# Expert stage of a hybrid kernel: blocks of 96 rows in place of 128, and a second layer with stationary weights

## The chip, the cores and the metric

The kernel runs on one core of a Trainium2 chip. The metric is the device time of one execution in microseconds; lower is better. The profile is one execution, seen by the hardware profiler.

## The reference, cut to what matters

The input is one image of 512 channels and 32 x 32 positions, 1024 tokens of 512 features after its first stages. Two decaying scans, two Mamba layers, a quantized linear layer and a third state-space layer come first and are not touched. The last stage is a mixture of experts:

```python
gate_probs = softmax(u @ gate_w.T)            # u: layer norm of t, [1024, 512]; 8 experts
top_v, top_i = top_k(gate_probs, 2)
for e in range(8):
    h = silu(u @ w1[e] + b1[e])               # w1[e]: [512, 2048]
    y = h @ w2[e] + b2[e]                     # w2[e]: [2048, 512]
    out = out + y * comb_w[..., e:e + 1]      # comb_w: top_v at the chosen experts, else 0
```

Each token is computed by its two experts alone: 2048 token rows over the 8 experts. The gate of the reference, evaluated on its inputs, gives the experts 266, 254, 233, 267, 261, 249, 260 and 258 rows.

## The kernel before, in words

Five stages follow each other (`stages` in `program`); each engine runs its own program, and semaphores order them. The change is in `stage_moe` alone (lines 1988 to 2425). A product in full precision is made of three with 16-bit factors: both operands are split in a high and a low half (`w_hi`, `w_lo`, `x_hi`, `x_lo`, `h_hi`, `h_lo`), and high x high, high x low and low x high are summed in PSUM. One "pair" below is one weight load (LDWEIGHTS) and its matmul.

Prelude (986 us and before in the profile): VectorE (DVE) normalises the tokens, TensorE (PE) computes the logits, DVE picks two experts a token and counts. Each expert's rows are laid in blocks of 128, so expert `e` has `nb[e] = ceil(rows / 128)` blocks, 3, 2, 2, 3, 3, 2, 3, 3 and 21 in all. `plan` holds for each block its expert and which of two sides of the weight buffers it uses. GpSimd (POOL) scatters a table `who` of token and weight for each slot of each block, in 16 indirect transfers (`tell`), and reads it back (L2399).

Blocks: PE runs `blocks` (L2044): a loop of LEAST = 16 iterations and a second loop, a second copy of the code, up to MOST = 23, in which an `If` skips the iterations past the total. In a block s, PE

- reads its expert and side from `plan` (L2354, L2355: two loads to a register), waits for the weights and for `x_lo`, and branches on the side (L2358) to one of two copies of `layer1`;
- layer 1 (L2349): the weights are stationary, the block's 128 rows are the moving operand: 16 groups of 128 hidden features x 4 x 3 = 192 pairs, each 128 columns wide;
- `turn(s + 1)` (L2336): four transposes of the next block's gathered rows `xg`;
- layer 2 (L2370): `h` is stationary and the weights move, 16 x 3 = 48 pairs, each 512 columns wide, into bank 5. The side is a register in the address.

Meanwhile ScalarE (ACT) and DVE walk `experts` (L2053), up to 8 blocks an expert, where blocks past the count are skipped. For each block DVE adds the bias (L2195), ACT applies Silu (L2275) and rounds to `h_hi` (L2277), DVE makes `h_lo` (L2202), four times; then ACT makes `x_hi` (L2244) and DVE `x_lo` (L2239) of the next block. In the first two blocks of an expert, `pieces` prepares the next expert's weights, 4 of 8 pieces in each: ACT rounds a piece of `raw` to `w_hi` (L2235), DVE makes `w_lo` (L2229), and SyncE (SP) loads the next 1 MB into the freed `raw` (L2075). At the end of a block DVE waits for layer 2 and writes `y`, bank 5 times the row's weight (L2217). POOL gathers the rows of block s + 2 (L2379), waits for `y` and adds it to the output by an indirect transfer (L2412).

Semaphores around the change: `y_mm` (layer 2 done) lets DVE read bank 5 and ACT overwrite `h_hi`; `y_ev` (`y` written) lets PE write bank 5 again (L2367) and POOL send; `wlo_done` counts pieces of weights; `turned` lets ACT make `x_hi`; `who_in` tells that the table has been read back.

Of the kernel before, what the change touches and what calls it, by code (L numbers as in the profile page):

```python
# [42 lines left out]
class Core:  # L43


    def __init__(self, nc, ctx, ins, out):
# [1941 lines left out]
def stage_moe(core, ps):  # L1988
# [30 lines left out]
    xg, x_hi, x_lo = sb("xg", [P, D]), sb("x_hi", [P, KD, P], F16), sb("x_lo", [P, KD, P], F16)  # L2019
    hb = sb("hb", [P, 2, EX_GB * P])  # L2020
    h_hi, h_lo = sb("h_hi", [P, EX_FG, EX_GB * P], F16), sb("h_lo", [P, EX_FG, EX_GB * P], F16)
    y = sb("y", [P, D])
# [80 lines left out]
    def dve(e):  # L2103
        own = Chain(e, dve_own)
        e.sem_inc(hlo_done, HLO0)
        e.sem_inc(y_ev, YEV0)
# [476 lines left out]
```

## Time and profile before

| | |
|---|---|
| Times of three runs | 1468.41, 1473.11, 1473.13 us, median 1473.11 |
| Span of the profiled execution | 1469.3 us (its own time with what lies around the span is not given apart) |
| PE busy over the span | 1237.3 us, 84% |
| Mean granted PE clock over the span | 0.91 of full speed |
| First expert matmul, last one | 986.05 us, 1454.86 us |
| Expert blocks | 21 |

How to read it: all times in the rows are from the start of the span. A matmul's duration runs through the pipeline, so the pace of PE is read from the starts of successive matmuls, not from their mean durations. PEclk is the clock that PE was granted, in parts of full speed: 1.00 is 2.4 GHz, 0.50 is 1.2 GHz. A name that ends in q is the sequencer of an engine, which takes the instructions in order, does waits, register work and branches itself, and passes the rest to the engine ahead of time.

### The profile page before, as it was taken

What the parts mean: (1) busy time and instruction counts of PE and PEld (TensorE: products, weight loads), DVE (VectorE), ACT (ScalarE), POOL (GpSimd) and SP (SyncE); (2) the same over time, 40 slices, a digit from 0 to 9 for tenths busy, and PEclk for the clock granted to TensorE, in tenths of its full rate; (3) what the DMA queues carried; (4) which work ended last, traced back from release to release, by engine and by line L of the source; (5) the groups of instructions that cost most, each with busy time, mean ns of one, the idle gap of its engine ahead of it and who ended that gap; (6) DMA issues with size and microseconds to landing.
All of it is one profiled execution on the core that took longest, in us unless ns stands there. A gap on an engine that the chain in (4) does not pass through costs nothing.

```text
span 1469.3 us, 33539 instructions
## 1 busy us (share of the span) xinstructions
PE 1237.3 (84%) x12366; PEld 848.8 (58%) x12367; DVE 1016.8 (69%) x1663; ACT 761.8 (52%) x1227; POOL 298.5 (20%) x363
## 2 busy tenths in 40 slices
PE   3735799998588999847489999768999999999996
PEld 2205576775466677423345555636677677767674
DVE  3668888888788888869567667475567755476432
ACT  2236577677666767622643424424466655375331
POOL 0121223332222333422000000034111111111111
PEclk9766999999899999979599999658999999999998
DMA  4043000003200000320220000328347564446111
GB/s 147 1 155 123 13 5 5 5 3 115 69 12 6 5 4 4 104 119 11 97 115 0 0 0 0 134 107 254 136 143 250 191 201 136 143 168 219 24 26 22
DMA packets 38129, 120.26 MB, mean 82 GB/s; under 512 B 9960, under 2 KB 14184, under 8 KB 28080
## 3 DMA queue, kind: packets, MB, share of 16 engines
q1 hardware_dynamic: 32416, 107.28, 20.3%
q0 software_dynamic: 5648, 12.13, 4.1%
q8 instruction: 39, 0.64, 0.2%
q14 instruction: 26, 0.21, 0.0%
HBM read 105.61 MB, written 12.76 MB: 81 GB/s over the span
## 4 chain that ended last, share of the span: by engine, by line
PE 47%; DVE 4%; ACT 2%; issue 2%; POOL 0%; POOLq 0%; DVEq 0%; ACTq 0%
PE banks L2349 16%; PE banks L2370 15%; PE banks L1880 7%; PE banks L1910 3%; PE banks L2319 1%; PE banks L2302 1%; PE banks L1936 1%; PE banks L2336 1%; PE banks L1949 1%; ACT ab_wi_hi L1749 1%; PE banks L2295 1%; PE banks L1959 1%; DVE f_qa L1418 0%; PE banks L1933 0%; ACT ab_un L1783 0%
## 5 line engine op out<-in xcount | busy, mean ns | idle before, releaser
L2349 PE MATMUL banks<-eb_x_hi,eb_w_hi 128*128 128x128 f16 x1344 | 228.7, 220 | 4.7 <-DVE eb_w_lo L2229 4.7
L2349 PE MATMUL banks<-eb_x_lo,eb_w_hi 128*128 128x128 f16 x1344 | 228.6, 220 | 0.0
L2349 PE MATMUL banks<-eb_x_hi,eb_w_lo 128*128 128x128 f16 x1344 | 228.6, 220 | 0.0
L1118 PE MATMUL banks<-mb_u_hi,mb_wi_hi 128*128 (+3 forms) x1088 | 190.7, 221 | 12.4 <-ACT mb_ca L845 10.7
L1118 PE MATMUL banks<-mb_u_hi,mb_wi_lo 128*128 (+3 forms) x1088 | 190.4, 221 | 0.0
L1118 PE MATMUL banks<-mb_u_lo,mb_wi_hi 128*128 (+3 forms) x1088 | 190.2, 221 | 0.0
L2229 DVE TENSOR_TENSOR eb_w_lo<-eb_raw,eb_w_hi 128x2048 f32 (+1 forms) x64 | 142.6, 2287 | 23.0 <-ACT eb_w_hi L2235 16.0
L647 DVE SCALAR_TENSOR_TENSOR mb_ca<-mb_xp,mb_par,mb_ca 128x128 f32<-128x128 f32 x384 | 149.5, 451 | 5.2 <-ACT mb_ca L845 3.4
L2349 PEld LDWEIGHTS banks<-eb_x_hi,eb_w_hi 128*128 128x128 f16 x1344 | 132.4, 99 | 7.4 <-issue 5.1
L2349 PEld LDWEIGHTS banks<-eb_x_lo,eb_w_hi 128*128 128x128 f16 x1344 | 132.4, 98 | 2.4
L2349 PEld LDWEIGHTS banks<-eb_x_hi,eb_w_lo 128*128 128x128 f16 x1344 | 132.4, 99 | 0.0
L2370 PE MATMUL banks<-eb_w_hi,eb_h_hi 128*128 x336 | 129.0, 384 | 0.0
L2370 PE MATMUL banks<-eb_w_lo,eb_h_hi 128*128 x336 | 128.8, 383 | 0.0
L2370 PE MATMUL banks<-eb_w_hi,eb_h_lo 128*128 x336 | 128.6, 383 | 0.0
L1118 PEld LDWEIGHTS banks<-mb_u_hi,mb_wi_hi 128*128 128x128 f16 (+1 forms) x1088 | 108.5, 100 | 24.1 <-issue 22.6
L2275 ACT ACT_TABLE_LOAD x21 | 26.9, 1283 | 181.8 <-DVE eb_hb L2195 181.8
L1118 PEld LDWEIGHTS banks<-mb_u_hi,mb_wi_lo 128*128 128x128 f16 (+1 forms) x1088 | 108.6, 100 | 7.2 <-issue 1.1
L696 DVE SCALAR_TENSOR_TENSOR mb_M<-mb_E,banks 128x512 f32<-128x512 f32 x128 | 83.5, 682 | 39.9 <-ACT mb_E L958 39.6
L2195 DVE TENSOR_TENSOR eb_hb<-banks,eb_b 128x512 f32<-128x512 f32 x84 | 57.1, 690 | 76.0 <-PE banks L2349 51.0
L1118 PEld LDWEIGHTS banks<-mb_u_lo,mb_wi_hi 128*128 128x128 f16 (+1 forms) x1088 | 108.6, 100 | 0.0
L2235 ACT CAST eb_w_hi<-eb_raw 128x2048 f32 x56 | 102.2, 1898 | 0.0
L958 ACT ACTIVATE mb_E<-banks 128x512 f32<-128x512 f32 x128 | 73.0, 596 | 34.8 <-PE banks L1189 26.5
(441 smaller groups left out, 2842.6 us busy)
## 6 DMA issues: line engine op xcount, KB each, us to landing
eb_raw<-e_w SPq DMA_DIRECT2D x64, 1024.0 KB, 6.0
mb_ring<-m_in_w SPq DMA_DIRECT2D x8, 1072.0 KB, 6.5
ab_raw<-a_in_w SPq DMA_DIRECT2D x4, 1154.0 KB, 9.0
mb_ring<-m_out_w SPq DMA_DIRECT2D x4, 1024.0 KB, 5.3
xcm<-x_cm SPq DMA_DIRECT2D x4, 512.0 KB, 5.1
t_res<-x_tm SPq DMA_DIRECT2D x1, 2048.0 KB, 8.9
t_kept<-t_res SPq DMA_DIRECT2D x8, 256.0 KB, 2.0
mb_wi_hi<-t_kept SPq DMA_DIRECT2D x1, 2048.0 KB, 9.2
```

Source lines behind the costliest of these rows:

```text
L647: x = e.scalar_tensor_tensor(out=ca[:, j, :], in0=xp[:, j, k:k + P], scalar=par[:, MB_CVW + 4 * j + k:MB_CVW + 4 * j + k + 1], in1=ca[:, j ...
L696: e.scalar_tensor_tensor(out=M[:, MB_HG * k:MB_HG * (k + 1), :], in0=E[:, 512 * (k % MB_ER):512 * (k % MB_ER + 1)].rearrange("p (h t) -> p ...
L958: e.activation(E[:, 512 * (k % MB_ER):512 * (k % MB_ER + 1)], ps[:, 3 + k % 2, :], ACT.Exp).then_inc(exped, 1)
L1118: x = e.matmul(ps[0:width, bank, n * P:(n + 1) * P], a[:, k, f:f + width], b[:, k, ds(i * P, P)], start=(k == 0 and m == 0), stop=(k == KD ...
L1880: x = e.matmul(out, a[:, k, ds(i * P, P)], b[:, k, col:col + width], start=(k == 0 and m == 0), stop=(k == KD - 1 and m == 2))
L1910: x = e.matmul(ps[:, 0, :], a[:, j * P:(j + 1) * P], b[:, j, :], start=(j == 0 and m == 0), stop=(j == JD - 1 and m == 2))
L2195: e.tensor_tensor(hb[:, j % 2, :].rearrange("p (c n) -> p c n", c=EX_GB), ps[:, j, :].rearrange("p (c n) -> p c n", c=EX_GB), b1[:, ds(x, ...
L2229: e.tensor_tensor(w_lo[:, side, n, :], raw[q], w_hi[:, side, n, :], ALU.subtract).then_inc(wlo_done, 1)
L2235: e.copy(w_hi[:, side, n, :], raw[q]).then_inc(whi_done, 1)
L2275: e.activation(hb[:, j % 2, :], hb[:, j % 2, :], ACT.Silu).then_inc(silu_done, 1)
L2349: o = e.matmul(ps[:, j, c * P:(c + 1) * P], a[:, side, k, f * P:(f + 1) * P], b[:, k, :], start=(k == 0 and m == 0), stop=(k == KD - 1 and ...
L2370: o = e.matmul(ps[:, 5, :], a[:, j, c * P:(c + 1) * P], b[:, ds(side, 1), KD + j, c * D:(c + 1) * D].rearrange("p o c -> p (o c)"), start= ...
```

## The change

Blocks have ROWS = 96 rows. The experts then need 3 blocks each, 24 in all; LEAST is 22, MOST 29, and the number of iterations that `experts` can take for one expert (BLOCKS) goes from 8 to 11. The table `who` starts one block later (a first block of slots belongs to nobody). Layer 1 keeps its 192 pairs, with 96 columns each. Layer 2 takes the weights as the stationary operand, as layer 1 does: 192 pairs of 96 columns in place of 48 of 512; it has two copies of its code, one a side, behind an `If` of its own. Its result is the transpose of what is sent, so ACT copies it from bank 5 to `yt`, PE turns it back (four transposes into bank 6) during the next block, between layer 1 and `turn`, and DVE weighs it then, ahead of its `pieces`. What was sent at the end of block s is sent in block s + 1, and a last `turn_back`, `weigh` and `send` stand behind the loops. POOL's order in a block stays gather, then send.

```diff
-BLOCKS = TOK // P
-FILLED = TOPK * TT + E + 1
-MOST = FILLED - 2
-LEAST = TOPK * TT
+ROWS = 96
+BLOCKS = -(-TOK // ROWS)
+MOST = (TOPK * TOK + E * (ROWS - 1)) // ROWS
+LEAST = -(-TOPK * TOK // ROWS)
+FILLED = MOST + 3
...
+        e.memset(yt[:], 0.0).then_inc(yt_done, 1)
...
@@ dve, block
             lower_x(e, s + 1)
+            weigh(s)
             pieces()
-            e.wait_ge(y_mm, s + 1 + YMM0)
+
+        def weigh(s):
+
+            e.wait_ge(yt_mm, s + 1)
             e.wait_ge(y_sent, s + YSENT0)
             e.wait_ge(who_in, 16)
             core.apart(e)
             e.tensor_copy(row[:], who[:, ds(s, 1), 0])
-            e.tensor_scalar(y[:], ps[:, 5, :], who[:, ds(s, 1), 1], None, ALU.mult).then_inc(y_ev, 1)
+            e.tensor_scalar(y[:], ps[0:ROWS, 6, :], who[:, ds(s, 1), 1], None, ALU.mult).then_inc(y_ev, 1)
...
@@ act, block
             upper_x(e, s + 1)
             pieces()
+            e.wait_ge(yt_mm, s + 1)
+            e.wait_ge(y_mm, s + 1 + YMM0)
+            core.apart(e)
+            e.copy(yt[:], ps[:, 5, 0:KD * ROWS]).then_inc(yt_done, 1)
...
@@ pe
+        def turn_back(s):
+
+            e.wait_ge(yt_done, s + 1)
+            e.wait_ge(y_ev, s + YEV0)
+            core.apart(e)
+            for k in range(KD):
+                x = e.transpose(ps[0:ROWS, 6, k * P:(k + 1) * P], yt[:, k * ROWS:(k + 1) * ROWS], core.ident[:])
+            x.then_inc(yt_mm, 1)
...
+        def layer2(s, side):
+
+            for j in range(EX_FG):
+                e.wait_ge(hlo_done, s * EX_FG + (j + 1 + HLO0))
+                if j == 0:
+                    e.wait_ge(yt_done, s + 1)
+                for c in range(EX_GB):
+                    for k in range(KD):
+                        for m, (a, b) in enumerate(((w_hi, h_hi), (w_lo, h_hi), (w_hi, h_lo))):
+                            o = e.matmul(ps[:, 5, k * ROWS:(k + 1) * ROWS],
+                                         a[:, side, KD + j, c * D + k * P:c * D + (k + 1) * P],
+                                         b[:, j, c * ROWS:(c + 1) * ROWS],
+                                         start=(j == 0 and c == 0 and k == 0 and m == 0),
+                                         stop=(j == EX_FG - 1 and c == EX_GB - 1 and k == KD - 1 and m == 2))
+            o.then_inc(y_mm, 1)
...
                 layer1(s, 1)
+            turn_back(s)
             turn(s + 1)
             e.wait_ge(wlo_done, x * EX_PIECES + EX_PIECES)
-            for j in range(EX_FG):
-                e.wait_ge(hlo_done, s * EX_FG + (j + 1 + HLO0))
-                if j == 0:
-                    e.wait_ge(y_ev, s + YEV0)
-                for c in range(EX_GB):
-                    for m, (a, b) in enumerate(((h_hi, w_hi), (h_hi, w_lo), (h_lo, w_hi))):
-                        o = e.matmul(ps[:, 5, :], a[:, j, c * P:(c + 1) * P],
-                                     b[:, ds(side, 1), KD + j, c * D:(c + 1) * D].rearrange("p o c -> p (o c)"),
-                                     start=(j == 0 and c == 0 and m == 0), stop=(j == EX_FG - 1 and c == EX_GB - 1 and m == 2))
-            o.then_inc(y_mm, 1)
+            with e.If(side < 1):
+                layer2(s, 0)
+            with e.Else():
+                layer2(s, 1)
 
         blocks(e, block)
+        turn_back(e.value_load(plan[0:1, 2 * E:2 * E + 1], min_val=LEAST, max_val=MOST))
@@ pool, behind the loops
         total = e.value_load(plan[0:1, 2 * E:2 * E + 1], min_val=LEAST, max_val=MOST)
-        e.wait_ge(y_out, total * 16)
+        send(total)
+        e.wait_ge(y_out, total * 16 + 16)
```

## Rows read from the trace of the kernel before

**Rows 1.** The page: busy time of each engine, and the chain that ended last.

```profile
PE 1237.3 (84%) x12366; PEld 848.8 (58%) x12367; DVE 1016.8 (69%) x1663; ACT 761.8 (52%) x1227; POOL 298.5 (20%) x363
...
PE banks L2349 16%; PE banks L2370 15%; PE banks L1880 7%; PE banks L1910 3%; PE banks L2319 1%; PE banks L2302 1%; PE banks L1936 1%; PE banks L2336 1%; PE banks L1949 1%; ACT ab_wi_hi L1749 1%; PE banks L2295 1%; PE banks L1959 1%; DVE f_qa L1418 0%; PE banks L1933 0%; ACT ab_un L1783 0%
```

**Rows 2.** Busy time by stretch: block 2, then blocks 2 to 19.

```profile
core 0: us, PE busy (x) PEld busy (x) DVE busy (x) ACT busy (x) POOL busy (x), PEclk, DMA share, GB/s
...
1041.43:1062.96 21.53, 21.53 (x246) 15.85 (x245) 9.44 (x13) 6.67 (x10) 3.08 (x3) 1.00 0.53 181
1041.43:1434.00 392.57, 390.04 (x4401) 286.44 (x4400) 229.02 (x248) 206.62 (x228) 56.84 (x54) 1.00 0.46 150
```

**Rows 3.** Timeline of PE at the borders of two blocks: start, duration, line.

```profile
1031.07 0.38 PE L2370 MATMUL banks<-eb_w_hi,eb_h_hi 128*128 x1
...
1041.22 0.38 PE L2370 MATMUL banks<-eb_w_hi,eb_h_lo 128*128 x1
1041.43 0.22 PE L2349 MATMUL banks<-eb_x_hi,eb_w_hi 128*128 128x128 f16 x1
...
1052.10 0.22 PE L2349 MATMUL banks<-eb_x_hi,eb_w_lo 128*128 128x128 f16 x1
1052.15 0.61 PE L2336 MATMUL banks<-ident,eb_xg 128*128 128x128 f32 x4
1052.60 0.38 PE L2370 MATMUL banks<-eb_w_hi,eb_h_hi 128*128 x1
```

**Rows 4.** Instructions of single lines in 1037 to 1053 us: ns min/median/max, first to last start.

```profile
L2047 PEldq ALU_OP  x1: 32/32/32, 1037.6 to 1037.6; - x1
...
L2344 PEldq FUSED_REGOPS  x1: 42/42/42, 1039.8 to 1039.8; - x1
...
L2358 PEldq COMPARE_BRANCH  x1: 172/172/172, 1051.2 to 1051.2; - x1
```

**Rows 5.** One line, L1109, 396 to 400 us: pairs with 32 columns.

```profile
L1109 PEld LDWEIGHTS banks<-mb_wi_hi,mb_u_hi x32: 95/95/96, 396.1 to 398.4; 128*128 128x128 f16 x32
L1109 PE MATMUL banks<-mb_wi_hi,mb_u_hi x32: 176/176/189, 396.1 to 398.5; 128*128 128x32 f16 x32
```

**Rows 6.** Costliest groups of 900 to 1470 us: DVE and ACT beside a block.

```profile
L2229 DVE TENSOR_TENSOR eb_w_lo<-eb_raw,eb_w_hi 128x2048 f32 (+1 forms) x64 | 142.6, 2287 | 23.0 <-ACT eb_w_hi L2235 16.0 <-ACT eb_w_hi L2252 7.0
...
L2202 DVE TENSOR_TENSOR eb_h_lo<-eb_hb,eb_h_hi 128x512 f16<-128x512 f32 x84 | 57.7, 687 | 44.2 <-ACT eb_h_hi L2277 44.1
...
L2275 ACT ACTIVATE eb_hb<-eb_hb 128x512 f32<-128x512 f32 x84 | 52.9, 630 | 31.9 <-DVE eb_hb L2195 31.4
```

**Rows 7.** The branch L2358: all of them, those of 1340 to 1360 us; code loads.

```profile
L2358 PEldq COMPARE_BRANCH  x32: 68/172/7712, 985.8 to 1432.0; - x32
...
L2358 PEldq COMPARE_BRANCH  x2: 81/1738/3394, 1341.5 to 1352.8; - x2
...
q8 instruction: 39, 0.64, 0.2%
```

**Rows 8.** Busy time by stretch, columns as in rows 2: the clock around idle time.

```profile
1354.00:1357.00 3.00, 0.52 (x3) 0.55 (x4) 1.98 (x3) 1.25 (x2) 0.00 (x0) 0.94 0.28 54
1357.00:1360.00 3.00, 3.00 (x9) 1.21 (x9) 0.69 (x1) 2.54 (x3) 1.19 (x2) 0.50 0.00 0
350.00:352.00 2.00, 0.86 (x3) 0.19 (x2) 1.93 (x3) 2.00 (x4) 0.00 (x0) 1.00 1.01 429
352.00:354.00 2.00, 0.72 (x3) 0.20 (x2) 2.00 (x4) 1.97 (x4) 0.79 (x1) 0.78 0.08 30
673.00:676.00 3.00, 1.37 (x9) 0.88 (x9) 2.97 (x6) 1.28 (x2) 1.26 (x1) 1.00 0.03 8
676.00:680.00 4.00, 2.55 (x13) 1.10 (x11) 3.83 (x9) 0.69 (x1) 1.26 (x1) 1.00 0.00 0
```

**Rows 9.** The end: the loop L2049 from 1451 us, then the timeline from 1454 us.

```profile
L2049 PEldq COMPARE_BRANCH  x3: 86/208/218, 1451.3 to 1452.8; - x3
...
1454.86 0.38 PE L2370 MATMUL banks<-eb_w_hi,eb_h_lo 128*128 x1
1455.60 0.15 DVE L2216 CAST eb_row<-eb_who 128x1 uint32 x1 [7.80 <-PE banks L2370]
1455.73 0.75 DVE L2217 TENSOR_SCALAR eb_y<-banks,eb_who 128x512 f32<-128x512 f32 x1
1457.32 1.59 POOL L2412 DMA_INDIRECT out<-eb_y,eb_row  x1 [9.23 <-DVE eb_y L2217]
```

**Rows 10.** Timeline of POOL at 1009 us: the table `who` is read back.

```profile
1010.22 1.62 POOL L2399 DMA_DIRECT2D eb_who<-who_table  x1 [6.67 <-DMA out<-t_res]
```

More of the change, by code:

```diff
@@ L2018, in stage_moe @@
     slotf, slot = sb("slotf", [P, TOPK, TT]), sb("slot", [P, TOPK, TT], U32)
-    xg, x_hi, x_lo = sb("xg", [P, D]), sb("x_hi", [P, KD, P], F16), sb("x_lo", [P, KD, P], F16)
+    xg, x_hi, x_lo = sb("xg", [ROWS, D]), sb("x_hi", [P, KD, ROWS], F16), sb("x_lo", [P, KD, ROWS], F16)
     hb = sb("hb", [P, 2, EX_GB * P])
-    h_hi, h_lo = sb("h_hi", [P, EX_FG, EX_GB * P], F16), sb("h_lo", [P, EX_FG, EX_GB * P], F16)
-    y = sb("y", [P, D])
-    mine, who, row = sb("mine", [P, TOPK * TT, 2]), sb("who", [P, TABLE, 2]), sb("row", [P, 1], U32)
+    h_hi, h_lo = sb("h_hi", [P, EX_FG, EX_GB * ROWS], F16), sb("h_lo", [P, EX_FG, EX_GB * ROWS], F16)
+    hr = [hb[:, b, 0:EX_GB * ROWS] for b in range(2)]
+    yt, y = sb("yt", [P, KD * ROWS]), sb("y", [ROWS, D])
+    mine, who, row = sb("mine", [P, TOPK * TT, 2]), sb("who", [ROWS, TABLE, 2]), sb("row", [ROWS, 1], U32)
     un_dram, who_dram = core.un_dram, core.who_dram
-    place, tok16 = sb("place", [P, EARLY * P], F16), sb("tok16", [P, TT], F16)
-    rows, row_x = sb("rows", [P, EARLY], U32), sb("row_x", [P, 1], U32)
+    place, tok16 = sb("place", [P, EARLY * ROWS], F16), sb("tok16", [P, TT], F16)
+    rows, row_x = sb("rows", [ROWS, EARLY], U32), sb("row_x", [ROWS, 1], U32)
     marks = [h[:].rearrange("p a b -> p (a b)").rearrange("p (n s) -> p n s", n=TT) for h in (h_hi, h_lo)]
@@ L2149, in dve @@
             own(e.tensor_tensor(before[:, i + 1, :], before[:, i, :], tot[:, i, :], ALU.add))
-        own(e.tensor_scalar(nb[:], before[:, TT, :], 1.0 / P, 0.5 - 0.5 / P, ALU.mult, ALU.add))
+        own(e.tensor_scalar(nb[:], before[:, TT, :], 1.0 / ROWS, 0.5 - 0.5 / ROWS, ALU.mult, ALU.add))
         own(e.tensor_scalar(nb[:], nb[:], EX_MAGIC, None, ALU.add))
@@ L2154, in dve @@
         own(e.tensor_tensor(first[:], cum[:], nb[:], ALU.subtract))
-        own(e.tensor_scalar(first_slot[:], first[:], float(P), None, ALU.mult))
+        own(e.tensor_scalar(first_slot[:], first[:], float(ROWS), float(ROWS), ALU.mult, ALU.add))
         own(e.tensor_tensor(pos[:], ps[:, 7, TT * E:2 * TT * E].rearrange("p (i x) -> p i x", i=TT), mask[:], ALU.subtract))
@@ L2169, in dve @@
         e.wait_ge(listed, 1)
-        e.tensor_copy(rows[:], ps[:, 4:4 + EARLY, 0]).then_inc(rows_done, 1)
+        e.tensor_copy(rows[:], ps[0:ROWS, 4:4 + EARLY, 0]).then_inc(rows_done, 1)
         for i in range(TT):
@@ L2224, in dve @@
         experts(e, pieces, block)
+        weigh(e.value_load(plan[0:1, 2 * E:2 * E + 1], min_val=LEAST, max_val=MOST))
     def lower(e, x, side, n, q):
@@ L2238, in lower_x @@
         e.wait_ge(xhi_done, s + 1)
[L2239 removed]
+        e.tensor_tensor(x_lo[:], ps[:, 4, 0:KD * ROWS].rearrange("p (k n) -> p k n", k=KD), x_hi[:], ALU.subtract)\
             .then_inc(xlo_done, 1)
@@ L2243, in upper_x @@
         e.wait_ge(turned, s + 1)
-        e.copy(x_hi[:], ps[:, 4, :].rearrange("p (k n) -> p k n", k=KD)).then_inc(xhi_done, 1)
+        e.copy(x_hi[:], ps[:, 4, 0:KD * ROWS].rearrange("p (k n) -> p k n", k=KD)).then_inc(xhi_done, 1)
     def act(e):
@@ L2274, in block @@
                     e.wait_ge(y_mm, s + YMM0)
-                e.activation(hb[:, j % 2, :], hb[:, j % 2, :], ACT.Silu).then_inc(silu_done, 1)
+                e.activation(hr[j % 2], hr[j % 2], ACT.Silu).then_inc(silu_done, 1)
                 e.wait_ge(silu_done, s * EX_FG + (j + 1))
-                e.copy(h_hi[:, j, :], hb[:, j % 2, :]).then_inc(hhi_done, 1)
+                e.copy(h_hi[:, j, :], hr[j % 2]).then_inc(hhi_done, 1)
             upper_x(e, s + 1)
             pieces()
+            e.wait_ge(yt_mm, s + 1)
+            e.wait_ge(y_mm, s + 1 + YMM0)
+            core.apart(e)
+            e.copy(yt[:], ps[:, 5, 0:KD * ROWS]).then_inc(yt_done, 1)
         def pieces(x, side, i, start):
```

35 lines of the change are left out of this document (18 added, 17 removed).

## The prediction

> **What bounds the kernel now.** I read the page first, for the engines and the chain, then busy time by stretch, then the timeline at the borders of a block, and last the sequencer's instructions, line by line. PE is busy for 84% of the span, and the two expert lines, L2349 and L2370, hold 31% of the chain [rows 1]. From block 2 to block 19 PE is busy in 390.04 of 392.57 us at full clock, while DVE is busy for 229 us, ACT for 207 us and the DMA engines for 46% [rows 2]. So the stage is PE's stream, and a block costs 21.53 us [rows 2]. Its parts are the starts in the timeline: layer 2 from 1031.07 to 1041.22, 48 matmuls, 216.0 ns from start to start; layer 1 from 1041.43 to 1052.10, 192 matmuls, 55.9 ns; four transposes, 0.45 us [rows 3]. There is no idle time at either border.
>
> Why not? The sequencer runs ahead. It was done with layer 2's last pair at 1037.6, and that pair started at 1041.22, 3.6 us or 17 pairs later; it was done with layer 1's last pair at 1051.2, which started at 1052.10, 0.9 us or again some 17 pairs later [rows 3, 4]. From 1037.6 to 1039.8 it did the border's own work, loop branch, two loads from `plan`, waits and side branch, 2.2 us [rows 4], under cover of 3.6 us of layer 2 that PE still had queued.
>
> **The change, part by part.**
>
> *Columns.* 21 blocks become 24, since each expert's count (233 to 267) needs three blocks of 96; the 21 of before are what the same counts give at 128. The pace is a line through two rows: (216.0 - 55.9) / 384 = 0.417 ns a column, so 96 columns take 55.9 - 32 x 0.417 = 42.5 ns. This holds if loading 128 stationary columns is no slower; pairs with 32 columns ran 96 in 2.4 us, 25 ns each, in a run longer than the sequencer's lead [rows 5]. So each layer costs 192 x 42.5 = 8.16 us, against 10.7 and 10.4 us.
>
> *Turns.* `turn_back` is four transposes like those in rows 3, 0.45 us; `turn` shrinks to about 0.34 us. In front of layer 2 the sequencer has more to do than before (a branch, three more waits, about 1.3 us by steps of 0.1 and branches of 0.17), and 0.72 + 0.79 us of queued work cover it: nothing.
>
> *The block's border.* The lead is 17 pairs, now 17 x 42.5 ns = 0.72 us in place of 3.6 us. The sequencer's work stays 2.2 us, and about 0.2 us come for the exit of the new `If` and for blocks whose branch is taken. PE then stands for 2.4 + 0.06 (first pair on its way) - 0.72 - 0.04 = 1.70 us. No row shows such a border run dry; it is bounded by 0, if the reads were somehow hidden, and by 2.4, with no lead. I take the worked value.
>
> *A block* is 8.16 + 0.79 + 8.16 + 1.70 = 18.81 us, and 24 of them 451.5 us. Before, 21 x 21.53 = 452.1. The stream gains 0.6 us: 41 us of columns are paid back at the borders.
>
> *DVE, ACT, POOL.* DVE: eight operations of 0.69 us become some 0.53, and `weigh` moves ahead of `pieces`, 4 x 2.29 us [rows 6]. With x_lo and `y` that is 5.7 + 9.2 = 15 us of 18.8. Its `pieces` end some 2 us into the next block, where the first bias is due after 2.0 us, and layer 2 wants the result at 9. ACT: `yt` adds 0.5 us, behind `pieces` and layer 2, in front of the next Silu, 0.63 us before, that has the whole of layer 1. Skipped iterations of `experts` go from 5 to 8, on sequencers that wait anyway. POOL and SP have the same transfers at 18.8 us a block; 8 MB for an expert in three blocks instead of two or three. Nothing; if a cover goes, the next block's layer 2 is late, by 1 or 2 us.
>
> *Start.* `weigh(0)` now waits for the table, read back by a transfer that is issued at 1010.22 [rows 10] and lands some 5 us later, and `pieces` and block 1's bias stand behind it, until about 1026. PE has layer 1 of block 1 until about then, because of the next item: nothing, at most 4 us.
>
> *Code.* L2358 took 0.17 us as a rule, but 7.7 us once and 3.39 us once, at 1352.8 [rows 7], in the first block of the second copy of the loop. I take these as jumps into code that wasn't loaded yet (39 loads in the whole run [rows 7]). The second one cost 3.39 - 0.9, and 1.5 more because PE then ran 3 us at half clock [rows 8]: 4.0 us. The new `If` has such a first exit in block 0, and blocks 22 and 23, in the second copy, jump twice to code not seen: three stalls of 3.39 - 0.72 + 1.5 = 4.2 us, and the old one goes. +8.5 us. Bounds: -4 (all prefetched) and +19 (7.7 us each, less what is covered).
>
> *End.* PE must skip five iterations, where it skipped two under the lead. Each costs 0.75 us (three branches in 1.5 us) [rows 9]: 3.7, and 0.9 for the load of the total, less 0.7 of lead, and 0.6 for the turn. Only then comes `y`, which stood 0.9 us behind the last matmul. POOL's two skipped iterations, 1.5 us, no longer follow the transfer. +3.0 us.
>
> *Sum.* -0.6 + 8.5 + 3.0 = +11 us on a span of 1469.3: 1480 us. The median of the runs is 3.8 us above that span, so the forecast is **1484 us**, its own range 1474 to 1494. A measurement of this kernel can tell about 0.5%, 7.4 us, from no change.
>
> **The rivals.**
>
> *A deeper lead (not slower).* If PE queued 32 pairs, not 17, the border would cost 1.70 - 15 x 0.0425 = 1.06 us: 24 x 0.64 = 15 us less, 1469 us. It decides as soon as the lead passes some 25 pairs. For: nothing in rows 3 and 4, where both layers give 17. The Trainium skill (TensorE: Matmul & The Clock Gate, architectural detail) gives PE a queue of 64 instructions, which would be these 32 pairs; the trace disagrees with 34 instructions.
>
> *Nothing to pay at the border (faster).* If the loads from `plan` and the branches ran under PE's stream and the code were there in time: 1484 - 24 x 1.70 - 12.5 = 1431 us. Against: the sequencer takes its instructions in order [rows 4].
>
> *The clock falls at the border.* 2.5 us of idle time in 1354 to 1357 were followed by a granted clock of 0.50 (1.2 GHz) for 3 us, and two pauses of 1.1 and 1.3 us in 350 to 354 by 0.78 and less [rows 8]. At 1.5 us a block that is +35 us, 1519 us. Against: pauses of 1.6 us in 673 to 680 left it at 1.00 [rows 8], and here 17 us of dense work surround each.
>
> *The code is fetched anew each block.* The loop grows from some 960 instructions to some 1600, four copies of 384 and the rest. If it no longer stays with PE, each of 22 blocks waits at one or two branches, 2.7 us each: 1543 us, or more. Against: after its first turn the present loop waits nowhere. The Trainium skill (Runtime: NRT & Kernel Launch, instruction fetch mechanics) says that PE's instruction memory holds 2048, yet that a taken branch beyond the present two 256-instruction blocks waits for a load. By the second half every side branch would wait now; the trace disagrees, with a median of 0.17 us.
>
> *Weight loads set the pace.* If pairs stay at 55.9 ns: 384 x 24 x 13.4 ns, less a longer lead, +118 us, 1602 us. Against: rows 5.
>
> **How the numbers follow.** Forecast 0.50; deeper lead 0.15; nothing to pay 0.10; clock 0.11; code 0.11; weight loads 0.03. Below 1465.7 us lie the free border (0.10), a third of the deeper lead (0.06) and a tail of the forecast (0.03): faster 0.19. Within 0.5% lie the rest of the deeper lead and 0.15 of the forecast: 0.24. Slower 0.57. The range, 1460 to 1545 us, takes in forecast, deeper lead, clock, and code at one branch a block; out are the free border, the weight loads and the worse half of the code.
>
> **What would show it.** Right: successive starts of both expert lines 42 to 43 ns apart; 24 blocks at 18.8 us; a pause of 1.7 us ahead of each first L2349-like matmul, put down to issue; clock 1.00; the sequencer's border still 2.2 to 2.5 us; three branches of 3 us or more; the last `y` some 5 us behind the last matmul of layer 2. Wrong: a pause under 1.2 us or over 2.2, pairs over 45 ns, DVE or ACT named ahead of layer 2 in the steady blocks, or branches that wait in every block.

## The result, and the profile after

| | before | after |
|---|---|---|
| median of the runs | 1470.76 us (4 runs) | 1491.46 us (4 runs, 1490.81 to 1493.57) |
| ratio | | 1.0141, 95% interval 1.0127 to 1.0155 |
| profiled execution | 1469.3 us | 1489.0 us |

The changed kernel is 1.4% slower. The forecast was 1484 us. On the profiled executions, against which the sum was made, +11 us was forecast and +19.7 came.

The page of the changed kernel, engines, code loads, chain by engine, and the group of layer 1's first pairs, answers to [rows 1, 7]:

```profile
PE 1206.5 (81%) x16654; PEld 936.9 (63%) x16655; DVE 1007.8 (68%) x1699; ACT 768.8 (52%) x1281; POOL 331.0 (22%) x373
...
q8 instruction: 44, 0.72, 0.2%
...
PE 41%; issue 5%; DVE 4%; POOL 2%; ACT 2%; DMA 1%; POOLq 0%; DVEq 0%; ACTq 0%
...
L2369 PE MATMUL banks<-eb_x_hi,eb_w_hi 128*128 128x96 f16 x1536 | 205.0, 209 | 50.4 <-issue 41.4
```

PE is busy for 31 us less than before, and yet the kernel is slower. PE stood still for 50.4 us ahead of the first pairs of layer 1, and 41.4 us of it go to "issue": no semaphore and no other engine, only PE's own sequencer. The other 9.0 us are put down to DVE's L2236: 5.1 ahead of block 0, the wait for the first weights, which was 4.7 before, and 3.9 at two later borders. At these two it is a name only. Behind blocks 1 to 20 the sequencer's instructions follow each other with at most 0.11 us between them, and apart from the loads none takes over 0.22 us, so it stood at no semaphore. "issue" grew from 2% of the chain to 5%; the same line of the page of before:

```profile
PE 47%; DVE 4%; ACT 2%; issue 2%; POOL 0%; POOLq 0%; DVEq 0%; ACTq 0%
```

Busy time by stretch, columns as in [rows 2]: block 2, then blocks 2 to 20.

```profile
1046.03:1065.12 19.09, 17.27 (x393) 17.13 (x393) 6.89 (x12) 6.18 (x11) 2.76 (x3) 1.00 0.54 191
1046.03:1407.53 361.50, 329.66 (x7449) 326.95 (x7449) 211.05 (x258) 202.65 (x257) 75.39 (x57) 1.00 0.45 157
```

19 blocks in 361.50 us are 19.03 each, 24 blocks in all. PE is busy for 91% of this stretch where it was busy for 99% of blocks 2 to 19 before [rows 2]. DVE, ACT and DMA are at 58, 56 and 45%, and the clock is at full speed.

The border between two of these blocks: PE's timeline, then single lines of the sequencer from 1137.9 to 1141.0 us (ns min/median/max, first to last start), answering to [rows 3, 4].

```profile
1138.68 0.21 PE L2382 MATMUL banks<-eb_h_hi,eb_w_lo 128*128 128x96 f16 x1
1138.72 0.21 PE L2382 MATMUL banks<-eb_h_lo,eb_w_hi 128*128 128x96 f16 x1
1140.77 0.21 PE L2369 MATMUL banks<-eb_x_hi,eb_w_hi 128*128 128x96 f16 x1 [1.84 <-issue]
...
1148.90 0.21 PE L2369 MATMUL banks<-eb_x_hi,eb_w_lo 128*128 128x96 f16 x1
1148.94 0.61 PE L2356 MATMUL banks<-ident,eb_yt 128*96 128x128 f32 x4
1149.38 0.50 PE L2347 MATMUL banks<-ident,eb_xg 96*128 96x96 f32 x4
1149.72 0.21 PE L2382 MATMUL banks<-eb_h_hi,eb_w_hi 128*128 128x96 f16 x1
```

```profile
L2401 PEldq COMPARE_BRANCH  x1: 169/169/169, 1138.0 to 1138.0; - x1
...
L2048 PEldq COMPARE_BRANCH  x1: 209/209/209, 1138.3 to 1138.3; - x1
...
L2390 PEldq TENSOR_LOAD <-eb_plan x1: 479/479/479, 1138.7 to 1138.7; - x1
...
L2391 PEldq TENSOR_LOAD <-eb_plan x1: 304/304/304, 1139.7 to 1139.7; - x1
...
L2394 PEldq COMPARE_BRANCH  x1: 68/68/68, 1140.6 to 1140.6; - x1
```

Read them together. At 1138.0 the sequencer is done with layer 2's last pair, which starts at 1138.72: 0.7 us ahead, 17 pairs. The lead was 17 pairs before too, but a pair of 512 columns lasted 216 ns and one of 96 lasts 42.5 ns (192 pairs from 1140.77 to 1148.90). The border work, a branch out of the new `If` and then, as before, the loop's branch, two loads, waits and the side's branch, runs from 1138.0 to 1140.7, and PE stands for 1.84 us of it. In the middle of the block the lines follow each other without a gap: the turns take 0.8 us and cover their own branches.

### The profile page after: what moved, and what is told of

The parts are those of the page before. It is cut to its first block, busy times and chain, and to the rows that moved or that the text cites. A ratio compares the mean times of both kernels' runs of the same rounds, so it can differ in the third digit from the quotient of the medians.

```text
span 1489.0 us, 42058 instructions
## 1 busy us (share of the span) xinstructions
PE 1206.5 (81%) x16654; PEld 936.9 (63%) x16655; DVE 1007.8 (68%) x1699; ACT 768.8 (52%) x1281; POOL 331.0 (22%) x373
## 4 chain that ended last, share of the span: by engine, by line
PE 41%; issue 5%; DVE 4%; POOL 2%; ACT 2%; DMA 1%; POOLq 0%; DVEq 0%; ACTq 0%
PE banks L2369 13%; PE banks L2382 12%; PE banks L1880 6%; PE banks L1910 3%; POOL who_table L2415 1%; PE banks L2313 1%; PE banks L1936 1%; PE banks L2356 1%; PE banks L1949 1%; POOL eb_row_x L2438 1%; ACT ab_wi_hi L1749 1%; PE banks L2306 1%; PE banks L1959 1%; PE banks L2347 1%; DMA eb_xg<-un_rows,eb_row_x 0%
## 5 line engine op out<-in xcount | busy, mean ns | idle before, releaser
L2369 PE MATMUL banks<-eb_x_hi,eb_w_hi 128*128 128x96 f16 x1536 | 205.0, 209 | 50.4 <-issue 41.4
L2369 PE MATMUL banks<-eb_x_lo,eb_w_hi 128*128 128x96 f16 x1536 | 204.8, 209 | 0.0
L2369 PE MATMUL banks<-eb_x_hi,eb_w_lo 128*128 128x96 f16 x1536 | 204.6, 209 | 0.0
L2382 PE MATMUL banks<-eb_h_hi,eb_w_hi 128*128 128x96 f16 x1536 | 200.9, 207 | 2.4 <-DVE eb_h_lo L2204 2.4
L2382 PE MATMUL banks<-eb_h_hi,eb_w_lo 128*128 128x96 f16 x1536 | 200.8, 207 | 0.0
L2382 PE MATMUL banks<-eb_h_lo,eb_w_hi 128*128 128x96 f16 x1536 | 200.8, 207 | 0.0
L2197 DVE TENSOR_TENSOR eb_hb<-banks,eb_b 128x384 f32<-128x384 f32 x96 | 53.4, 557 | 156.7 <-PE banks L2369 154.5
L2382 PEld LDWEIGHTS banks<-eb_h_hi,eb_w_hi 128*128 128x128 f16 x1536 | 151.5, 99 | 2.7 <-DVE eb_h_lo L2204 2.6
L2236 DVE TENSOR_TENSOR eb_w_lo<-eb_raw,eb_w_hi 128x2048 f32 (+1 forms) x64 | 142.6, 2287 | 14.5 <-ACT eb_w_hi L2242 7.5
L2382 PEld LDWEIGHTS banks<-eb_h_hi,eb_w_lo 128*128 128x128 f16 x1536 | 151.6, 99 | 0.0
L2382 PEld LDWEIGHTS banks<-eb_h_lo,eb_w_hi 128*128 128x128 f16 x1536 | 151.5, 99 | 0.0
```

What stands on the lines that cost most here:

```text
L2197: e.tensor_tensor(hr[j % 2].rearrange("p (c n) -> p c n", c=EX_GB), ps[:, j, 0:EX_GB * ROWS].rearrange("p (c n) -> p c n", c=EX_GB), b1[:, ...
L2236: e.tensor_tensor(w_lo[:, side, n, :], raw[q], w_hi[:, side, n, :], ALU.subtract).then_inc(wlo_done, 1)
L2369: o = e.matmul(ps[:, j, c * ROWS:(c + 1) * ROWS], a[:, side, k, f * P:(f + 1) * P], b[:, k, :], start=(k == 0 and m == 0), stop=(k == KD - ...
L2382: o = e.matmul(ps[:, 5, k * ROWS:(k + 1) * ROWS], a[:, side, KD + j, c * D + k * P:c * D + (k + 1) * P], b[:, j, c * ROWS:(c + 1) * ROWS], ...
```

## The experiments

Pause: from the start of layer 2's last pair to the start of the next block's first, mean over the blocks in the middle. Block: mean from first pair to first pair of the same blocks. Both from PE's starts. Ratios are against the kernel before on the same chip, 95% interval behind.

| kernel | median us | ratio | pause | block |
|---|---|---|---|---|
| before | 1470.8 | 1 | 0.22 | 21.5 |
| after | 1491.5 | 1.0141 (1.0127 to 1.0155) | 1.88 | 19.03 |
| e1 a third load at the border | 1522.0 | 1.0341 (1.0325 to 1.0357) | 2.55 | 20.52 |
| e2 the same load inside layer 2 | 1491.5 | 1.0133 (1.0116 to 1.0149) | 1.91 | 19.08 |
| e3 both loads inside layer 2 | 1465.1 | 0.9957 (0.9943 to 0.9972) | 0.42 | 17.77 |
| e4 96 rows, old layer 2 | 1503.8 | 1.0222 (1.0207 to 1.0237) | 0.22 | 18.87, each third 22 to 24 |
| e5 e4, y weighed in the next block | 1472.2 | 1.0012 (1.0002 to 1.0023) | 0.22 | 18.87 |
| e6 128 rows, new layer 2 | 1531.9 | 1.0416 (1.0398 to 1.0435) | 1.60 | 23.87 |
| e7 one loop | 1479.6 | 1.0051 (1.0036 to 1.0066) | 1.91 | 19.06 |
| e8 POOL's copy first | 1486.2 | 1.0109 (1.0091 to 1.0127) | 1.90 | 19.04 |
| e9 before, with e3's move | 1471.1 | 0.9996 (0.9986 to 1.0007) | 0.22 | 21.5 |
| e10 after, with e3, e7, e8 | 1447.1 | 0.9829 (0.9815 to 0.9843) | 0.43 | 17.77 |
| e11 before, with one loop | 1466.7 | 0.9959 (0.9945 to 0.9973) | 0.22 | 21.5 |
| e12 e10, both loads in one place | 1461.4 | 0.9934 (0.9918 to 0.9949) | 0.40 | 18.39 |

**e1: more work at the border.**

```diff
@@ pe, block, behind the two loads
+            e.value_load(plan[0:1, ds(s + PLAN_OWNER, 1)], min_val=0, max_val=E)
```

> The changed kernel with a third, unused value loaded from plan between the two loads of the border and the branch into layer 1. Theory (sequencer work at the border is bare, since PE holds only 17 pairs, 0.72 us): the load takes the sequencer about 0.6 us, all of it bare, so the pause ahead of layer 1 grows from about 1.9 to about 2.5 us and the time by 24 x 0.6 = 14 us, from 1491 to about 1506 us. Rival 1 (the pause belongs to PE or to a wait for x_lo or the weights, not to the sequencer's work): no change, 1491 us. Rival 2 (the clock): a pause over 2.4 us makes the clock fall in every block, as it did once after a pause of 2.42 us: 1.6 us more each, about 1540 us.

The pause grew by 0.67 us, to 2.55: the load is bare. But the time rose by 31 us, not by the 14 expected. The rest is the clock, the second rival, in half of the blocks: in 12 of blocks 2 to 21 layer 1 took 9.6 to 9.7 us in place of 8.1, against one such block in the changed kernel. Over these 20 blocks 20 x 0.67 = 13.4 us of pause and 11 x 1.6 = 17.6 us of low clock make 31.0, and 30.7 were measured. The profile puts 12 of the pauses down to DVE's L2236, but here too the sequencer's instructions leave no gap over 0.11 us, and those that wait take no longer. Busy time by stretch, columns as in [rows 2], two borders of e1 with the layer 1 behind each:

```profile
1127.20:1129.20 2.00, 0.05 (x1) 0.05 (x2) 0.00 (x0) 0.44 (x1) 0.00 (x0) 1.00 0.00 0
1129.20:1137.30 8.10, 8.10 (x192) 8.10 (x193) 2.70 (x5) 3.98 (x7) 0.00 (x0) 1.00 0.00 0
1146.20:1148.90 2.70, 0.24 (x7) 0.10 (x4) 2.70 (x2) 1.04 (x2) 0.00 (x0) 1.00 0.94 344
1148.90:1158.60 9.70, 9.70 (x191) 9.70 (x192) 4.34 (x6) 4.29 (x7) 0.00 (x0) 0.82 0.85 338
```

After a pause of 2.31 us the clock stayed, after one of 2.66 it fell, to 0.82 on average over that layer. The length alone doesn't decide: the clock also stayed at 1.00 after pauses of 2.68 and 2.80 us, and fell after 2.30, in e2 and e8 once each after 2.13 and 2.10. In the changed kernel it fell once among blocks 2 to 21, behind its longest pause, 2.42 us, to 0.50, that is 1.2 GHz (the pause, then the first 3.2 us of layer 1, which took 1.6 us longer than the others):

```profile
1157.80:1160.30 2.50, 0.28 (x7) 0.14 (x5) 2.50 (x2) 1.06 (x2) 0.00 (x0) 0.99 0.97 369
1160.30:1163.50 3.20, 3.20 (x41) 3.20 (x42) 1.86 (x1) 0.00 (x0) 0.00 (x0) 0.50 1.04 370
```

**e2: the same work under cover.**

```diff
@@ pe, layer2, behind the pairs of group j
+                if j == 1:
+                    e.value_load(plan[0:1, ds(s + PLAN_OWNER, 1)], min_val=0, max_val=E)
```

> The changed kernel with the same unused load in the middle of layer 2 (behind its second of four groups) in place of the border. Theory: 0.6 us of sequencer work fits under the 0.72 us of queued pairs, and the next 48 pairs build the lead up again (they were dispatched in about 1.4 us where PE takes 2.04): no change, 1491 us within 3. Rival (a load costs its time wherever it stands, because the sequencer sets PE's pace at 42.5 ns a pair): +14 us as at the border, about 1506 us.

Nothing: 1491.46 us, the changed kernel's own median. Layer 2 is 0.03 us longer. The same load costs 31 us at the border, the clock's share included, and nothing that the times show 96 pairs ahead of it. So it isn't the load, it is the place.

**e3: the border's work moved.**

```diff
+        def load_next(s, reg, at, top):
+            e.reg_mov(reg, e.value_load(plan[0:1, ds(s + at, 1)], min_val=0, max_val=top))
@@ pe, layer2, behind the pairs of group j
+                if j == 0:
+                    load_next(s + 1, x_reg, PLAN_OWNER, E - 1)
+                if j == 1:
+                    load_next(s + 1, side_reg, PLAN_SIDE, 1)
@@ pe, block
-            x = e.value_load(plan[0:1, ds(s + PLAN_OWNER, 1)], min_val=0, max_val=E - 1)
-            side = e.value_load(plan[0:1, ds(s + PLAN_SIDE, 1)], min_val=0, max_val=1)
+            x = e.snap(x_reg, min_val=0, max_val=E - 1)
+            side = e.snap(side_reg, min_val=0, max_val=1)
```

> The changed kernel, with the two loads from plan for the next block made inside layer 2 (one behind its first group, one behind its second) and kept in registers. Theory: the border keeps its three branches, register steps and waits, about 1.2 us, less the lead of 0.72: the pause falls from 1.9 to about 0.5 us, 24 x 1.4 = 34 us less, about 1457 us, 0.991 of the kernel before. Rival (the pause is a wait that would end no earlier, for x_lo, the weights or the transfers): 1491 us. In between would say that the loads in the middle of the layer are not free.

The pause fell to 0.42 us, a little under the 0.5 expected, and the kernel is now faster than the one before. 26 us came of 34. Layer 2 grew from 8.12 to 8.41 us (7 us in all), 0.14 us in each of the two groups that end with a load. And the turn of block 1, which waits for something else (e8), gave 1.9 back, and the layer 2 behind it another 2.4, at a granted clock of 0.50 over its first 3.1 us. Busy time by stretch, block 6 and then blocks 2 to 20:

```profile
1116.68:1134.47 17.79, 17.56 (x392) 17.18 (x393) 9.16 (x13) 11.85 (x15) 5.05 (x3) 1.00 0.08 16
1045.69:1383.29 337.60, 333.53 (x7449) 326.48 (x7449) 208.96 (x258) 202.78 (x258) 73.68 (x57) 1.00 0.48 167
```

PE is busy for 98.8% of the stretch, and DVE, ACT and the transfers keep up at 17.8 us a block.

**e9: the control.** The same move in the kernel before.

```diff
@@ pe, block of the kernel before, behind the matmuls of group j of layer 2
+                if j == 0:
+                    load_next(s + 1, x_reg, PLAN_OWNER, E - 1)
+                if j == 1:
+                    load_next(s + 1, side_reg, PLAN_SIDE, 1)
...
```

> Control: the kernel before, with the same two loads from plan moved into layer 2 (behind its first and second group of 12 matmuls of 512 columns) and kept in registers. Theory: its border was covered by 3.6 us of queued matmuls, so there is nothing to gain: 1471 us, within 0.3% of the kernel before; the same move took 26 us off the changed kernel. Rival (the loads cost at any border, and the gain of e3 came from dropping their cost as such): about 15 to 25 us less, 1450.

Nothing. What was covered by 3.6 us of queued matmuls cost nothing, so taking it away gains nothing.

**e4: half of the change, blocks of 96 rows.**

```diff
@@ pe, layer2
-                    for k in range(KD):
-                        for m, (a, b) in enumerate(((w_hi, h_hi), (w_lo, h_hi), (w_hi, h_lo))):
-                            o = e.matmul(ps[:, 5, k * ROWS:(k + 1) * ROWS], ...
+                    for m, (a, b) in enumerate(((h_hi, w_hi), (h_hi, w_lo), (h_lo, w_hi))):
+                        o = e.matmul(ps[0:ROWS, 5, :], a[:, j, c * ROWS:(c + 1) * ROWS],
+                                     b[:, ds(side, 1), KD + j, c * D:(c + 1) * D].rearrange("p o c -> p (o c)"), ...
@@ dve, block
-            weigh(s)
             pieces()
+            e.wait_ge(y_mm, s + 1 + YMM0)
...
```

> Half of the change: blocks of 96 rows, but layer 2 as before (h stationary, 48 matmuls of 512 columns, no turning back, y weighed in its own block). Theory: 17 pairs of 216 ns cover the border as before, so no pause; a block is 8.16 + 0.34 + 10.37 = 18.9 us, 24 of them 453 us, 0.9 us more than before; no second side branch, so no more first visits to code than before; the end skips five iterations of which two us are bare: about 1475 us, level with the kernel before within 0.5%. Rival (96 rows themselves are what costs: transfers or DVE fall behind at 18.9 us a block): 1490 us or more.

A miss, by 29 us. The steady block was the 18.87 us expected, but in every third of the blocks 2 to 20 layer 2 began 2.6 to 3.7 us late. In five of these blocks it also took 11.7 to 11.9 us in place of 10.15, at a granted clock of 0.86 over the layer 2 of block 6. Timeline of DVE, the instructions of the loop L2065 in `experts` on DVE's sequencer (columns as above), and PE's waits over blocks 2 to 20 (us in total, times, longest):

```profile
1058.76 0.75 DVE L2218 TENSOR_SCALAR eb_y<-banks,eb_who 96x512 f32<-96x512 f32 x1
1066.57 1.02 DVE L2196 TENSOR_TENSOR eb_hb<-banks,eb_b 128x384 f32<-128x384 f32 x2 [7.06 <-PE banks L2350]
```

```profile
L2065 DVEq COMPARE_BRANCH  x9: 50/56/66, 1058.9 to 1064.5; - x9
```

```profile
PE banks L2362 <- DVE eb_h_lo L2203: 18.1, 6, 3.6
```

The bias of that block was due at 1060.1, 2.0 us into layer 1, and came at 1066.57. In between DVE's sequencer skipped eight iterations of the loop for an expert's further blocks, 0.70 us each, and made the two loads for the next expert, 1.6 us. That loop has 9 iterations at 96 rows and 6 at 128. The changed kernel is spared this, since there DVE weighs y in mid-block and skips while PE runs layer 2; e4 had put the weighing back behind layer 2 and the skipping behind that. The late starts, with that of block 21, are 21 us and the low clock is 8: together the 29 us of the miss.

**e5: the same half, with the skipping under layer 2.**

```diff
@@ dve, block
         def block(x, s, pieces):
+            with e.If(s > 0):
+                weigh(s)
             for j in range(EX_FG):
...
             pieces()
-            e.wait_ge(y_mm, s + 1 + YMM0)
...
```

> The kernel of e4 (96 rows, layer 2 with h stationary), but y of a block is weighed by DVE at the start of the next block, ahead of its first bias, so that DVE goes through its skipped iterations and its loads while layer 2 still runs and not behind it. In e4's trace layer 2 started 2.7 to 3.8 us late in every third block, DVE having spent 5.7 us on eight skipped iterations and 1.6 us on two loads between weighing y and the first bias; seven such blocks cost 4.4 us each on average. Theory: they all fall to 18.87 us, 28 to 31 us less than e4, about 1475 us, level with the kernel before. Rival (transfers of weights, which 96 rows ask for at a shorter distance, end those waits): 1500 us as e4.

As expected, 31.5 us less than e4. PE waits for nobody (busy time by stretch, blocks 2 to 20):

```profile
1037.59:1396.14 358.55, 358.55 (x4638) 273.38 (x4636) 213.11 (x259) 194.71 (x238) 54.86 (x57) 1.00 0.48 159
```

So 96 rows alone change the time by 0.1%: 24 x 18.87 is 453 us against 452.

**e6: the other half, the new layer 2 with 128 rows.**

```diff
-ROWS = 96
+ROWS = 128
-    b1, b2 = sb("b1", [P, E, EX_FB]), sb("b2", [E, D])
+    b1, b2_yt = sb("b1", [P, E, EX_FB]), sb("b2_yt", [P, D])
+    b2 = b2_yt[0:E, :]
-    yt, y = sb("yt", [P, KD * ROWS]), sb("y", [ROWS, D])
+    yt, y = b2_yt, sb("y", [ROWS, D])
```

> The other half: the changed kernel with blocks of 128 rows (layer 2 with stationary weights, turned back, sent a block later; the buffer that is turned back shares the place of b2, which is used up by then). Theory: a pair takes 55.9 ns in both layers, the lead of 17 pairs is 0.95 us, the pause 1.88 + 0.72 - 0.95 = 1.65 us; a block is 10.7 + 0.9 + 10.7 + 1.65 = 24.0 us, 21 of them 504 us, 52 more than before, and the code and the end cost what they cost in the changed kernel (12 us): about 1535 us. Rival (PE holds a stretch of time or of data and not a number of pairs: the pause stays at 1.9 us or goes): the pause in the trace tells it, 0.25 us a block.

Layer 2 with stationary weights costs 61 us at 128 rows, 49 of them in the steady blocks (21 x (23.87 - 21.52)). The border in PE's timeline, and the branch that ends the sequencer's layer 2:

```profile
1144.23 0.22 PE L2383 MATMUL banks<-eb_h_lo,eb_w_hi 128*128 128x128 f16 x1
1145.87 0.23 PE L2370 MATMUL banks<-eb_x_hi,eb_w_hi 128*128 128x128 f16 x1 [1.43 <-issue]
```

```profile
L2402 PEldq COMPARE_BRANCH  x1: 169/169/169, 1143.3 to 1143.3; - x1
```

The lead is 1144.23 - 1143.30 = 0.93 us, at 55.9 ns a pair again 17 pairs, and the pause is 1.60 us where 1.65 were expected. With 0.7 us at 42.5 ns and 3.6 at 216 that makes three lengths of pair and one count. Each half alone is no gain: e5 is level with the kernel before, and e6 is slower. Only the two together shorten both layers.

**e7: the loop written once.**

```diff
@@ blocks (PE, POOL)
-        with e.Fori(0, LEAST) as s:
-            block(s)
-        with e.Fori(LEAST, MOST) as s:
-            with e.If(s < total):
-                block(s)
+        with e.Fori(0, total) as s:
+            block(s)
```

> The changed kernel, the loop over blocks written once and run to the number of blocks found at run time (PE and POOL), in place of 22 iterations plus a second copy with a condition for each further one. Theory: block 22 loses its first visits to code (27.7 us, back to 19.0: 8.7 less) and the end its skipped iterations (3.2 less): about 1480 us. Rival (what costs in block 22 is something that its place in time brings, the clock or a transfer): 1488 us, with block 22 as long as now.

Measured 1479.57. Busy time by stretch for block 22, first in the changed kernel, then in e7:

```profile
1426.69:1454.37 27.68, 20.75 (x393) 20.34 (x393) 5.46 (x11) 6.18 (x11) 2.68 (x3) 0.88 0.10 18
```

```profile
1427.92:1446.79 18.87, 17.27 (x392) 17.12 (x393) 5.46 (x11) 6.18 (x11) 2.66 (x3) 1.00 0.12 21
```

8.8 us of the block's 27.7 were first visits to code and the low clock behind them. In the changed kernel these were two stalls: one of 2.8 us between two starts in layer 1, 12 pairs in, with no long branch in it, and the branch L2401, 3.3 us, which made PE wait 2.7 us ahead of layer 2. The code loads fell from 44 to 38, and the end, from layer 2's last pair on, from 17.6 to 14.0 us.

**e11: the kernel before with that loop.** The diff is e7's, and nothing else.

> The kernel before, with its loop over blocks written once and run to the number found at run time. Theory: block 16, its first in the second copy of the loop, took 25.9 us in place of 21.5, and the end had two skipped iterations of which little was bare: 4.4 less and up to 1 more, about 1466 us. This is what the kernel before has to be set against if the changed one is given the same loop. Rival (as for e7): no change.

1466.7 us: the kernel before can have 0.4% too, and this is the one that a repaired version has to beat.

**e8: who holds up POOL's copy.**

```diff
@@ dve, block
             weigh(s)
+            e.wait_ge(idx_done, 1)
             pieces()
```

> The changed kernel, and DVE waits, ahead of its first w_lo subtractions behind weigh(0), until POOL has copied its first row of indices. In the trace that copy, 96 values, took 8.81 us while DVE ran four subtractions of 2.28 us beside it, where all others take 0.18 us, and the gather behind it made PE's turn in block 1 wait 2.65 us. Theory (POOL's copy is held up by DVE's large operations): the copy takes 0.2 us, the turn of block 1 waits nowhere, 2.6 us less, about 1489 us. Rival (the first copy is slow by itself, as code or a table is loaded for it): it still takes about 9 us and the time is 1491 or more.

Lines of DVE, POOL and PE from the timeline of the changed kernel, then POOL's of e8:

```profile
1018.32 8.88 DVE L2236 TENSOR_TENSOR eb_w_lo<-eb_raw,eb_w_hi 128x2048 f32 x4
...
1018.44 8.81 POOL L2438 CAST eb_row_x<-eb_who 96x1 uint32 x1 [4.60 <-issue]
1028.09 0.96 POOL L2411 DMA_INDIRECT eb_xg<-un_rows,eb_row_x  x1 [0.84 <-POOL eb_row_x L2438]
...
1035.56 0.52 PE L2347 MATMUL banks<-ident,eb_xg 96*128 96x96 f32 x4 [2.37 <-DMA eb_xg<-un_rows,eb_row_x]
```

```profile
1014.51 0.18 POOL L2439 CAST eb_row_x<-eb_who 96x1 uint32 x1 [4.41 <-issue]
1015.54 2.70 POOL L2412 DMA_INDIRECT eb_xg<-un_rows,eb_row_x  x1 [0.84 <-POOL eb_row_x L2439]
```

The copy of 96 numbers ended with the last of DVE's four subtractions: 8.81 us; ahead of them it takes 0.18. Not quite all the others took 0.18 us: three took 0.38 to 0.40, each beside DVE's L2204. The kernel before already showed the effect, with one such subtraction (DVE's second ended at 1018.96, the copy at 1019.00):

```profile
1014.47 4.49 DVE L2229 TENSOR_TENSOR eb_w_lo<-eb_raw,eb_w_hi 128x2048 f32 x2
1016.91 2.09 POOL L2406 CAST eb_row_x<-eb_who 128x1 uint32 x1 [5.07 <-issue]
```

Block 1 fell from 23.98 to 21.36 us, the 2.6 expected. The median fell by 5.3; in this profile the stage also begins 2.5 us earlier, which has nothing to do with the edit: in the profiles of these kernels it begins anywhere from 934.8 to 938.8. The Trainium skill (SBUF — State Buffer, SBUF: two separate sides) says that VectorE and GpSimd share one pair of ports, which a VectorE operation with two inputs in SBUF takes as a whole for its duration, against a GpSimd operation that reads SBUF. The trace agrees: DVE's L2236 reads two tiles and POOL's L2438 reads one, and the copy ended when the subtractions did. It adds that the copy did not get its turn between four such operations in a row.

**e10: the three repairs together.** The diffs of e3, e7 and e8, with the loads one group later:

```diff
@@ pe, layer2 of e3
-                if j == 0:
+                if j == 1:
                     load_next(s + 1, x_reg, PLAN_OWNER, E - 1)
-                if j == 1:
+                if j == 2:
                     load_next(s + 1, side_reg, PLAN_SIDE, 1)
```

> The changed kernel with the three repairs together: the two loads for the next block inside layer 2 (now behind its second and third group, since behind the first and second they cost 0.29 us a block in e3), the loop written once and run to the number found at run time, and DVE's first w_lo subtractions behind POOL's first copy of indices. Worked from e3's 1465.1 us: 22 x 0.25 = 5.5 less for the place of the loads, 5.40 - 0.82 = 4.6 less for the turn of block 1, 11.5 less for the loop (e7): about 1444 us, 0.982 of the kernel before. If the repairs overlap, 1450 to 1455. If the place of the loads doesn't matter, 1449.

1447.14 us, 3 more than the 1444 expected and 2 less than the 1449 for the case that the place of the loads doesn't matter. It didn't: layer 2 still took 8.4 us. Both kernels are beaten, the one before by 1.7%, and its version with one loop (e11) by 1.3%.

**e12: both loads in one place.**

```diff
@@ pe, layer2 of e10
                 if j == 1:
                     load_next(s + 1, x_reg, PLAN_OWNER, E - 1)
-                if j == 2:
                     load_next(s + 1, side_reg, PLAN_SIDE, 1)
```

> The kernel of e10 with both loads behind the second group of layer 2. In e10's trace each load keeps the sequencer for 0.86 us against a lead of 0.72, and layer 2 is 0.28 us longer for the two of them (8.40 in place of 8.12), that is 0.14 each. Theory (a pause is the sequencer's work at one place less the lead, wherever that is): 1.72 - 0.72 = 1.0 us a block in place of 0.28, 24 x 0.72 = 17 us more than e10, about 1464 us, layer 2 at 9.1 us. Rival (the 0.14 is a cost of a load itself): no change, 1447 us.

14.2 us more than e10 and layer 2 at 9.05 us, so 0.65 more a block where 0.72 were expected. Wherever the sequencer has something else to do, PE loses that work less the lead, and next to nothing (0.03 us in e2) when the work is shorter.

## Why the prediction held, and which terms were off

Against the span of before, +19.7 us were measured and +11 forecast. The mechanism was right, and so was the way the time would move. The sum was 8.8 us short (19.7 against 10.9): the start stood at nothing and cost 6.4, of which 1.8 had passed before the stage and are not the change's; the stream and the code cost 3.7 and 1.8 more than forecast; and 3.1 us that no term named, most of them in block 0, came back. Without these 3.1 us the median would have been 1494.6 us, just past the forecast's own range of 1474 to 1494; that it lies inside is in part luck.

- *Columns: right.* 42.5 ns a pair, 8.12 us a layer (8.16 worked out), in both layers. Weight loads don't set the pace when 96 columns move and the weights have 128.
- *Turns and the middle of the block: right.* 0.82 us from layer to layer, no stall.
- *The border: right, 0.14 short.* 1.88 us from start to start where 1.70 and the ordinary 0.04 were forecast. The lead was 17 pairs, 0.70 us. The border's work behind blocks 1 to 20 was 2.53 us on average, 2.30 to 3.07, not 2.4; the longest is the border where L2390's load, 0.48 us above, took 0.86. A block is 19.03 us in place of 18.81: 0.14 of the difference is the border, the rest mostly the one fall of the clock, 1.6 us spread over 19 blocks. Over the stream that is +3.1 us where -0.6 stood: 24 x 19.03 - 1.88 against 21 x 21.52 - 0.22.
- *DVE, ACT, POOL in the steady blocks: right*, and e4 shows what the cover was. "Skipped iterations go from 5 to 8, on sequencers that wait anyway" holds only because `weigh` moved; without that it costs 31 us.
- *Code: right in size, in part by luck.* Block 22 lost 8.6 us against a steady block (two stalls of 4.2 forecast, as branches in blocks 22 and 23; both came in block 22, and one lay inside layer 1 and not at a branch), and e7 gave 8.8 back. The first exit of the new `If`, 3.8 us of branch, cost 3.7 of waiting and 2.4 of low clock at block 1; the old stall of 4.4 went. 8.6 + 6.1 - 4.4 = 10.3, where 8.5 stood. Only one other branch of PE took over 1 us, L2394 in block 0, 6.4 us, where L2358 had taken 7.7 before; L2401 has a median of 169 ns over 36.
- *Start: wrong.* It stood as "nothing, at most 4". `weigh(0)` and POOL's first copy of indices are released by the same transfer, and DVE's four subtractions right behind the one held up the other: PE's turn in block 1 waited 2.65 us. That the move would set DVE's large operations beside POOL's first copy was not seen. The first expert matmul was also 3.7 us later. Of that 1.8 had passed before the stage began, and 1.65 are in the listing matmuls, 32 pairs which took 2.50 us in every kernel with 96 rows and 0.85 in every one with 128, e6 among them. Their weights are the marks of a block's rows, so with 96 rows they have 96 columns. At the same granted clock, 0.50, the pairs follow each other every 81 ns where 128 columns gave 27, and their weight loads take 195 ns and not 104 (below: after, then before). That such a load is slower with 96 columns than with 128 was not in the prediction, and the expert layers of these two kernels don't show it, since their weights have 128 columns in both. No run changed these columns alone.

```profile
L2337 PEld LDWEIGHTS banks<-eb_tok,eb_h_hi x16: 154/195/195, 973.1 to 974.9; 128*96 128x96 f16 x16
L2326 PEld LDWEIGHTS banks<-eb_tok,eb_h_hi x16: 102/104/113, 971.3 to 971.9; 128*128 128x128 f16 x16
```

- *End: right.* +3.1 us, from layer 2's last pair to the end, 3.0 forecast, and part by part: 4.1 us from there to the turn (3.9 forecast), and 1.6 less from POOL's transfer to the end (1.5 forecast).

Sum: 3.7 (start) + 3.1 (stream) + 10.3 (code) + 2.7 (turn) - 3.1 (block 0, which takes 9.5 us over a steady block beside that exit, where it took 12.3, and three small waits of before) + 3.1 (end) = 19.8, and the executions differ by 19.7.

The rivals: a deeper lead is out, since 17 pairs showed at 42.5 and 55.9 ns. Nothing to pay at the border is out (e1, e3). The clock at the border stood at 1.00 in all but one of the blocks from 2 to 21 and cost 1.6 us in all; but e1 shows that 0.67 us more of pause would have let it in, and e2 and e8 that it can fall after 2.1 us, so the kernel was closer to that case than the chance of 0.11 says. Code fetched anew and weight loads that set the pace are out.

## What to carry to other kernels

In these kernels PE's sequencer ran a fixed number of pairs ahead, 17 at all three lengths of pair, and not a fixed time: whoever makes matmuls shorter also shortens the cover for loop ends, register loads and branches. Before shortening them, add up the sequencer's work at each border and set it against 17 pairs at the new pace; then spread that work through the dense part, one piece at a time, each shorter than the lead. And when an operation is moved on one engine, look at what it now runs beside on the engine that it shares a port with, and at the loops that its sequencer skips.

## What the runs showed of the hardware that was not expected

- POOL's copy of 96 values stood for 8.81 us beside four back-to-back DVE operations, 2.28 us each, and took 0.18 us without them.
- The clock's answer to a pause is not a matter of its length alone: 12 of the 20 pauses ahead of blocks 2 to 21 in e1, 2.30 to 2.84 us, were followed by a lower clock, often every second one, and in e7 a pause of 2.45 was not while the next, of 2.35, was. In e2 and e8 it fell once each after 2.13 and 2.10. What decides between them stayed open.
- Weight loads of 96 columns were slower than loads of 128: in the listing matmuls, where one column moves, a pair every 81 ns against 27, and in e4's layer 2 loads of 123 ns against 99 in the kernel before, hidden there behind 512 moving columns at 216 ns.
- A loaded register costs PE's sequencer 0.6 to 0.86 us with the register steps around it: the third load of e1 added 0.67 us to the pause, and the load into a kept register took 0.86. A skipped iteration with its condition costs DVE's sequencer 0.70 us.
